# One-hots of the table products in layer 1: an operation with two tensor inputs in place of one with a scalar

**Profiler page.** How to read it: one execution, slowest core, us unless ns; L and a number is a source line. 1 busy time by engine, 2 the same in 40 slices (tenths; PEclk the granted TensorE clock), 3 DMA queues, 4 the chain that set the end, 5 groups by cost and what they waited for, 6 DMA issues and landing times.

```text
span 2439.5 us, 62513 instructions
## 1 busy us (share of the span) xinstructions
PE 2030.2 (83%) x16764; PEld 1796.8 (74%) x16764; DVE 1672.0 (69%) x5119; ACT 868.1 (36%) x2978; POOL 1519.5 (62%) x1421
## 2 busy tenths in 40 slices
PE   3795688888888897999999997489888899888896
PEld 2683577787778786888888886477777777777785
DVE  5867677777777765665656565667767676676676
ACT  0200122222222234333333333444445444444444
POOL 0403777777776731777777771377777676776770
PEclk8555799899999998999999998799999999999998
DMA  3002223222222223333333331566656565665662
GB/s 90 1 0 70 64 76 78 68 70 74 73 69 70 69 67 91 94 97 97 90 96 95 91 99 50 154 164 171 175 164 171 163 170 162 167 164 161 169 166 65
DMA packets 233607, 257.63 MB, mean 106 GB/s; under 512 B 65120, under 2 KB 200552, under 8 KB 233448
## 3 DMA queue, kind: packets, MB, share of 16 engines
q0 software_dynamic: 53312, 128.54, 20.2%
q1 hardware_dynamic: 180136, 127.44, 19.5%
HBM read 235.29 MB, written 19.84 MB: 105 GB/s over the span
## 4 chain that ended last, share of the span: by engine, by line
PE 41%; DVE 15%; issue 14%; DMA 13%; POOL 11%; DVEq 4%; SPq 1%; ACT 1%; POOLq 0%; ACTq 0%
DMA msg<-rows,picked 12%; POOL msg L770 11%; PE bank L971 6%; PE bank L951 4%; PE bank L1004 4%; PE bank L1060 3%; PE bank L960 3%; PE bank L1033 3%; PE bank L881 3%; PE bank L1038 3%; PE bank L1023 3%; DVE raw L1758 3%; DVE hot L1661 2%; PE bank L1063 2%; PE bank L1077 2%
## 5 line engine op out<-in xcount | busy, mean ns | idle before, releaser
L770 POOL DMA_INDIRECT msg<-rows,picked x1372 | 1471.1, 1072 | 598.4 <-issue 381.5
L1195 ACT ACTIVATE kept<-bank,weightS 128x128 f32<-128x128 f32 x1372 | 381.4, 374 | 802.9 <-PE bank L960 765.6
L971 PE MATMUL bank<-tables,kept 64*128 64x128 f32 x5488 | 376.2, 285 | 2.0 <-DVE S L1730 0.5
L960 PE MATMUL bank<-tables 128*128 128x128 f32 x2744 | 367.4, 284 | 9.3 <-issue 9.3
L951 PE MATMUL bank<-hot,msg 128*128 128x128 f32 x1568 | 257.9, 297 | 123.7 <-DVE S L1703 60.8
L971 PEld LDWEIGHTS bank<-tables,kept 64*128 64x128 f32 x5488 | 333.0, 192 | 30.4 <-ACT kept L1195 3.7
L960 PEld LDWEIGHTS bank<-tables 128*128 128x128 f32 x2744 | 327.2, 193 | 36.5 <-issue 9.7
L951 PEld LDWEIGHTS bank<-hot,msg 128*128 128x128 f32 x1568 | 213.0, 201 | 158.3 <-issue 123.2
L1716 DVE TENSOR_TENSOR tables<-iota,localS 128x768 f32<-128x768 f32 x224 | 218.1, 974 | 93.9 <-PE bank L971 91.7
L1033 PE MATMUL bank<-msg,ident 128*128 128x512 f32 (+1 forms) x336 | 161.8, 563 | 99.7 <-DMA msg<-rows,picked 99.5
L1710 DVE TENSOR_SCALAR tables<-lines,partIndex 128x768 f32<-128x768 bf16 x224 | 145.0, 647 | 136.3 <-DMA lines<-lists 95.6
(11 more groups left out here) (276 smaller groups left out, 2789.8 us busy)
## 6 DMA issues: line engine op xcount, KB each, us to landing
lines<-lists SPq DMA_DIRECT2D x245, 192.0 KB
msg<-rows,picked POOLq DMA_INDIRECT x1372
bwin<-brows SPq DMA_DIRECT2D x224, 64.0 KB
rows<-tables SPq DMA_DIRECT2D x28, 448.0 KB, 3.6
kept<-places SPq DMA_DIRECT2D x84, 128.0 KB
wT<-lists SPq DMA_DIRECT2D x49, 192.0 KB
kept<-places SPq DMA_DIRECT2D x84, 96.0 KB
lines<-lists SPq DMA_DIRECT2D x35, 224.0 KB
```

The lines of the kernel that those rows point to most:

```text
L770: pool.indirect_dma_start(out=msg[:, slot, 0:width], out_offset=None, in_=table[:, :], in_offset=bass.IndirectOffsetOnAxis(ap=picked[:, n, ...
L960: pe.matmul(got_bank(n, k), oneT(c % BUFS)[:, at:at + P], T[:, w, :], start=True, stop=True).then_inc(s_got, 1)
L971: last = pe.matmul(bank[4 + half][:, 0:P], kept[at, w % KEPT, :], hotP(c % BUFS)[at, k * P:(k + 1) * P], start=(w == 0), stop=(w == WINDOW ...
L1195: act.activation(kept[:, w % KEPT, :], got_bank(n, k), ACT.Copy, scale=weightS[:, ds(i * WINDOWS + w, 1)]).then_inc(s_evac, 1)
```

**Old kernel.**

| | value |
|---|---|
| time, median of 3 | 2432.49 us (2426.17 to 2433.01) |
| the profiled execution, its time | 2441.29 us |
| the profiled execution, its span | 2439.5 us |
| PE busy | 2030.2 us, 83% |
| DVE busy | 1672.0 us, 69% |
| POOL busy | 1519.5 us, 62% |
| ACT busy | 868.1 us, 36% |
| L1710, the one-hots of the table products, layers 0 and 1 | x224, 145.0 us, mean 647 ns |
| L770, the gathers of all layers | x1372, 1471.1 us, mean 1072 ns |

**Task.**

```python
def gcn_conv(x, edge_index, edge_weight, W, b, num_nodes):
    row, col = (edge_index[0], edge_index[1])
    deg = jax.ops.segment_sum(edge_weight, col, num_segments=num_nodes)
    dis = jnp.where(deg > 0, jax.lax.rsqrt(jnp.where(deg > 0, deg, 1.0)), 0.0)
    norm = dis[row] * edge_weight * dis[col]
    xl = x @ W
    msg = xl[row] * norm[:, None]
    out = jax.ops.segment_sum(msg, col, num_segments=num_nodes)
    return out + b
...
h = relu(gcn_conv(h, adj, w, W1, b1)); h = relu(gcn_conv(h, adj, w, W2, b2)); return h + res
...
w = sigmoid(relu(concat(x[src], x[tgt]) @ W1 + b1) @ W2 + b2)[:, 0]
agg = segment_sum(w[:, None] * x[src], tgt); out = layernorm(x + agg) * gamma + beta
```

**Patch.** In layer 0 the instruction stays as it is. In layer 1 the one-hots are `(lines == partIndex) * ones`, with `ones` a 128x128 f32 tile of 1.0, read anew for each window, as the second tensor. The values are the same.

```diff
-                    dve.tensor_scalar(oneT(c % BUFS)[:, 0:size], lines[:, c % BUFS, 0:size], partIndex[:, 0:1], None,
-                                      ALU.is_equal).then_inc(s_one, 1)
+                    if layer == 0:
+                        dve.tensor_scalar(oneT(c % BUFS)[:, 0:size], lines[:, c % BUFS, 0:size], partIndex[:, 0:1],
+                                          None, ALU.is_equal).then_inc(s_one, 1)
+                    else:
+                        by_row = lambda a: a[:, 0:size].rearrange("p (w f) -> p w f", f=P)
+                        dve.scalar_tensor_tensor(by_row(oneT(c % BUFS)), by_row(lines[:, c % BUFS, :]),
+                                                 partIndex[:, 0:1],
+                                                 ones[:, :].unsqueeze(1).to_broadcast([P, PART_SIZES[c], P]),
+                                                 ALU.is_equal, ALU.mult).then_inc(s_one, 1)
```

**Predicted.** GpSimd's gathers were taken to pace layer 1, with a TensorE and VectorE limb almost as tight. Between +5 us by that limb and -14 us by GpSimd alone it took almost nothing: 2431 us, within 2415 to 2447.

**Outcome.** The edit cost 1.6% of the run time.

The changed kernel took 2477.4 us (median of 4 runs, 2474.05 to 2486.98), the kernel before 2429.33 us in the same comparison (2425.81 to 2433.01). The ratio is 1.016, with a 95% interval of 1.0105 to 1.0215: slower, by 26 to 52 us.

What follows compares the result with a forecast made beforehand.

Steps and rivals of the forecast that it cites:

- GpSimd sets the pace of layer 1: Layer 1, 1000 to 1290 us: 222 gathers busy 222.8 us plus gaps of 67.7 us fill the 290 us.
- some 14 us to be had from its removal: Layer 1's 392 gathers give back 392 x 0.064 x 0.55 = 14 us once the tensor_scalar is gone.
- if gathers are held up by the tensor_scalars and not by operations with two tensors: Condition for layer 1's 14 us gain: gathers take 0.94 us undisturbed, 1.19 us beside the tensor_scalar.
- second limb: Layer 1 waits from a pair's last scatter through VectorE to TensorE and a gather; almost no slack, 9 us added there.
- The length of the new operation: On VectorE in layer 1: 0.96 us instead of 0.65, 0.31 us more on each of 112 parts, mostly off the path.
- The two limbs: Layer 1: +5 us by the TensorE and VectorE limb (9 us cost, some 4 us gain), -14 us by GpSimd alone.
- The strongest way to slower: VectorE delays TensorE after every fold by three parts, gathers gain nothing: 13 us, 2445 us; chance of slower overall 0.30.

**Why the prediction was wrong.**

The main cause of the slowdown: an operation on VectorE that reads two tensors from SBUF holds up the indirect gathers that GpSimd issues, and these gathers alone set the length of layer 1. In the changed kernel the 392 gathers of layer 1 went from 396.9 to 429.6 us, and layer 1, from the start of its first gather to the end of its last, from 516.1 to 548.8 us. With the tensor of ones read from PSUM, and the operation as long as ever (1.009 us), the gathers took 395.6 us and the kernel 1.0004 times the time before.

Point by point:

- That GpSimd sets the pace of layer 1 was right, and more strictly so than was said: in six kernels layer 1 took the sum of its gathers plus 119 us of fixed gaps.
- That the removed tensor_scalar of 0.65 us had been holding up gathers, with some 14 us to be had from its removal, was right in kind and nearly in size: 60 gathers of the kernel before were held by it, 11.4 us.
- The step that failed is the condition "if gathers are held up by the tensor_scalars and not by operations with two tensors". It had been read from two rows, of a gather of 0.94 us and one of 1.19 us beside the tensor_scalar (L1710), and the same stretch of the kernel before contradicts it. The gather of 0.94 us, at 1159.05 us, was taken for an undisturbed one, but it ran beside a tensor_scalar too, one that had started only 0.02 us ahead of it. And the next gather was held by the tensor_tensor (L1716), which reads two tensors from SBUF: it ended at 1161.32 us, 0.81 us after that operation.

```profile
1159.03 0.61 DVE L1710 TENSOR_SCALAR tables<-lines,partIndex 128x768 f32<-128x768 bf16 x1
1159.56 0.95 DVE L1716 TENSOR_TENSOR tables<-iota,localS 128x768 f32<-128x768 f32 x1
1160.29 1.03 POOL L770 DMA_INDIRECT msg<-rows,picked  x1 [0.30 <-issue]
```

  In the whole of layer 1 before, 54 gathers ended 0.82 us after the tensor_tensor, for 14.3 us, more than the tensor_scalar caused. The new operation itself then held 75 gathers (25.1 us), and 14 more were held by it and the tensor_tensor behind it together (20.2 us, 1.1 to 1.7 us each); the tensor_tensor alone held 29 (13.7 us). Held time in all rose from 26.6 to 59.0 us. The sum had a gain of 14 us where a loss of 33 us belonged.
- That TensorE and VectorE form a second limb of the loop beside GpSimd, with almost no slack, was wrong. The chain of waits had shown gathers that TensorE released inside the usual gap of 0.30 us, and this was taken for a tie. With 0.378 us more work on VectorE for every part the kernel stayed where it was (0.9996), and with both one-hot operations reading one tensor from PSUM, so that gathers were hardly held at all, layer 1 was 24 us shorter than with the ones alone in PSUM, its gaps unchanged. A release inside a gap that is there in any case is no wait.
- The length of the new operation was put at 0.96 us from its neighbour; it was 1.014 us. That cost nothing, as a spacer of 0.378 us ahead of the old operation cost nothing either.
- The two limbs gave +5 and -14 us, whose middle is -4.5 us; it was written down as almost nothing, 2431 us and not 2428. This slip of 3 us is not what made the forecast miss.
- The strongest way to slower that was named, 13 us by VectorE's longer preparation, was the wrong mechanism; the one at work was not among the rivals.

What stays open: the interval of the ratio is 26 to 52 us, and layer 1 accounts for 33. In the profiled executions layer 2, where nothing was changed, took 804.5 us before and 819.3 us after; 821.6 us with the new operation in two halves, and 803.9 to 807.1 us in the three variants that were as fast as before or faster. The granted TensorE clock of layer 2 was 0.97 in the two slower kernels and 0.98 in the other four, and TensorE was busy there for 719 to 720 us against 710 to 713 us. Whether this belongs to the change or to those executions wasn't tried. The clock of whole executions varies as well: at 0.912 the changed kernel took 2474.05 and 2476.47 us, and the kernel before, at 0.911 to 0.913 beside the variants, 2441.5 to 2452.45 us. That is 22 to 35 us apart and fits the 33 us of layer 1, but these executions were not taken beside one another.

**What to carry to other kernels.**

Where GpSimd issues gathers one after another and its gaps are all the same fixed length, the time of that stage is their sum, and what VectorE reads beside them matters more than how long it takes. Look for gathers that end a constant time after some VectorE operation, and sort all of them by it before pricing a change; two rows are too few. A small constant operand moved from SBUF to an idle bank of PSUM took the hold away and left the operations as long as they were. Done for both one-hot operations of the changed kernel, it made the kernel 1.1% faster than the one before (interval 0.2 to 2.0%).

**What the runs showed of the hardware.**

- A gather's issue takes 0.94 us undisturbed. It can be held at a point about 0.12 us after its start, until a VectorE operation ends, and then takes 0.81 to 0.83 us more. In layer 1 a tensor_scalar from bf16 to f32 did this to 37 gathers of the kernel before and a tensor_tensor to 54 of them, and a scalar_tensor_tensor to 75 of the changed kernel; the last two read two tensors from SBUF.
- Whether the new scalar_tensor_tensor held a gather went by how far into it the gather started: all 89 gathers that started 0.10 us or more into it, while it had at least 0.13 us left, were held, and none of the 16 that started at most 0.06 us into it or shortly ahead of it. With its ones in PSUM 81 gathers started 0.10 us or more into it in the same way, and it held none.
- There is a second place, near the end: in layer 1 before, 23 gathers ended 0.11 us after the tensor_scalar's end. In layer 1 of the changed kernel none did so after the operations with two tensors. The Trainium skill, in "SBUF — State Buffer", section "Who interferes with whom", lists `tensor_scalar` among the operations that can take the port pair shared with GpSimd in a 2-port mode; that it held gathers though it reads one tensor fits this, but in which mode it ran no run here shows.
- A held gather may be passed by a second VectorE operation that follows the first without a gap: 14 gathers of the changed kernel waited for both and took 1.1 to 1.7 us longer than undisturbed; others got in between the same two. What decides between the two wasn't found out.
- Reading the second tensor from PSUM left the length of the scalar_tensor_tensor as it was (1.009 against 1.014 us) and that of the tensor_tensor as well (0.950 against 0.951 us).
